# Two pre-activation 1x1 convolutions on eight cores: the residual addition of units 18 to 29 moved from VectorE to accumulating DMA

### Which function is being tuned?

```python
def _gn(v, G=32, eps=1e-5):
    B_, H_, W_, C_ = v.shape
    g = v.reshape(B_, H_, W_, G, C_ // G)
    m = jnp.mean(g, axis=(1, 2, 4), keepdims=True)
    s = jnp.var(g, axis=(1, 2, 4), keepdims=True)
    return ((g - m) / jnp.sqrt(s + eps)).reshape(v.shape)

# x: (8, 64, 128, 512) float32, W: (512, 512), b: (512,)
conv(X, W, b) = jnp.tanh(jnp.einsum('btsd,do->btso', X, W) + b)
x = x + conv(_gn(x), L0_conv_W, L0_conv_b)
x = x + conv(_gn(x), L1_conv_W, L1_conv_b)
return x
```

### What was edited?

For units 18 to 29 (`BY_DMA`) the output is put together in HBM. SyncE stores the residual, chunks 2 to 13 of the ring after layer 0, as soon as layer 0's additions have made it. ScalarE writes the tanh of these units over the residual in the ring, and no longer to PSUM or to the combined sums. GpSimd then issues one transfer of 256 KB for each of the 48 outputs, with `accum_op=ALU.add`, which adds the ring's block into the output. VectorE's 48 additions and SyncE's 12 later stores are gone. The first tanh of unit 18 and the first of GpSimd's transfers wait for all 12 early stores, and GpSimd waits at the end for its 48 transfers. `t1` of a pair is now made between these transfers. What waited for an addition of these units now waits for the tanh.

```diff
+BY_DMA = range(CHUNKS + 2, UNITS - 2)
@@
-        dve_outputs = [output for output in outputs if not by_pool(output[0])]
+        dve_outputs = [output for output in outputs if not by_pool(output[0]) and output[0] not in BY_DMA]
+        dma_outputs = [output for output in outputs if output[0] in BY_DMA]
 
         def sum_made(u, o):
             if by_pool(u):
                 return pool_added, pool_outputs.index((u, o)) + 1
+            if u in BY_DMA:
+                return tanh_done, output_count[u, o]
             return added, dve_outputs.index((u, o)) + 1
@@ def th_of(u, o):
+            if u in BY_DMA:
+                return ring[:, o, chunk_of(u)]
@@ def _(sp):
+            for u in dict.fromkeys(u for u, o in outputs):
+                if u + CHUNKS in BY_DMA:
+                    sp.wait_ge(*sum_made(u, KT - 1))
+                    sp.dma_start(out[u].rearrange("k p t -> p k t"), ring[:, :, u]).then_inc(first_stored, 16)
+
             for u in range(CHUNKS, UNITS):
                 c = chunk_of(u)
+                if u in BY_DMA:
+                    continue
@@
-            sp.wait_ge(stored, 16 * (CHUNKS - 1 + KT - 1 + len(HALF_CHUNKS)))
+            sp.wait_ge(stored, 16 * (CHUNKS - len(BY_DMA) - 1 + KT - 1 + len(HALF_CHUNKS)))
@@ def _(pool):
-            for u in SHARED:
+            def make_t1(u):
                 pool.wait_ge(steps_done, step_count[u - 2, KT - 1, 0])
                 if pair(u):
                     pool.wait_ge(*sum_made(SHARED[pair(u) - 1], 1))
                 for j in range(2):
                     pool.tensor_tensor(t1[:, j], ring[:, j, chunk_of(u + 1)], ring[:, j, chunk_of(u)], ALU.subtract)\
                         .then_inc(t1_ready, 1)
+            pool.wait_ge(first_stored, 16 * len(BY_DMA))
+            for u, o in dma_outputs:
+                pool.wait_ge(tanh_done, output_count[u, o])
+                pool.dma_start(out[chunk_of(u), o], ring[:, o, chunk_of(u)], accum_op=ALU.add).then_inc(dma_added, 16)
+                if u + 2 in SHARED and o == KT - 1:
+                    make_t1(u + 2)
+            pool.wait_ge(dma_added, 16 * len(dma_outputs))
@@ def squash(u, o):
-                    sums_of = th_of(u, o)
+                    sums_of = sum_of(name, o % 2)
@@
+                if (u, o) == dma_outputs[0]:
+                    act.wait_ge(first_stored, 16 * len(BY_DMA))
                 act.activation(th_of(u, o), sums_of, ACT.Tanh, ...)
@@ def add_each(*outputs):
                 for u, o in outputs:
-                    add(u, o)
+                    if u not in BY_DMA:
+                        add(u, o)
```

More of the change, by code:

```diff
@@ L233, in preact_conv_stack @@
         stored = sem("stored")
+        first_stored = sem("first_stored")
+        dma_added = sem("dma_added")
         def layer_of(u):
```

### What does the profiler show before the change?

The page is one execution under the profiler, slowest core; times in us unless marked ns, Lnnn a source line. Parts: engine busy times, 40 slices in busy tenths (PEclk is TensorE's granted clock), DMA queues, the critical chain, the costliest instruction groups (busy, mean ns, idle before and its releaser), DMA issues.

```text
span 368.3 us, 4638 instructions; the slowest of 8 cores (366.5 to 368.3 us)
## 1 busy us (share of the span) xinstructions
PE 362.8 (99%) x1596; PEld 299.1 (81%) x1596; DVE 320.6 (87%) x561; ACT 221.8 (60%) x343; POOL 83.0 (23%) x65
## 2 busy tenths in 40 slices
PE   8998999999999999999999999999999999999996
PEld 6876888888888888888888888888888888888885
DVE  1689899999999999998479879999999999699942
ACT  2559867773686555544535475786855776486532
POOL 0040714000008970005573323300030001300000
PEclk9999999999999999999999999999999999999999
DMA  8999998100000000000000003232063304530093
GB/s 203 317 337 286 331 302 252 28 2 0 1 2 1 0 2 1 0 3 0 0 2 0 0 2 147 81 138 93 0 225 119 114 2 154 189 117 0 0 330 127
DMA packets 19176, 35.96 MB, mean 98 GB/s; under 512 B 1616, under 2 KB 1872, under 8 KB 19152
## 3 DMA queue, kind: packets, MB, share of 16 engines
q1 hardware_dynamic: 19152, 35.66, 29.3%
HBM read 18.88 MB, written 16.78 MB: 97 GB/s over the span
## 4 chain that ended last, share of the span: by engine, by line
PE 90%; DMA 3%; SPq 3%; ACT 2%; issue 0%; DVE 0%; ACTq 0%
PE acc L540 30%; PE acc L541 30%; PE acc L542 30%; DMA ring<-x 3%; SPq L408 3%; ACT unused_terms L572 1%; ACT early_sums L647 1%; PE acc L555 0%; PE acc L554 0%; PE acc L553 0%; SPq L414 0%; ACT acc L810 0%; DVE ring L1203 0%; ACTq L571 0%; ACTq L568 0%
## 5 line engine op out<-in xcount | busy, mean ns | idle before, releaser
L540 PE MATMUL acc<-x_parts,w_lo 128*128 128x512 f32 x436 | 169.9, 390 | 1.4 <-ACT early_sums L647 1.3
L542 PE MATMUL acc<-x_parts,w_hi 128*128 128x512 f32 x436 | 169.7, 389 | 0.0
L541 PE MATMUL acc<-x_parts,w_hi 128*128 128x512 f32 x436 | 169.6, 389 | 0.0
L593 ACT ACTIVATE x_parts<-ring,moments 128x512 fp32r<-128x512 f32 x95 | 65.7, 718 | 55.7 <-PE acc L542 39.0
L540 PEld LDWEIGHTS acc<-x_parts,w_lo 128*128 128x128 f32 x436 | 81.9, 188 | 19.5 <-issue 2.2
L542 PEld LDWEIGHTS acc<-x_parts,w_hi 128*128 128x128 f32 x436 | 81.9, 188 | 17.0
L541 PEld LDWEIGHTS acc<-x_parts,w_hi 128*128 128x128 f32 x436 | 81.9, 188 | 16.8
L970 DVE SCALAR_TENSOR_TENSOR x_parts<-ring,moments,x_parts 128x512 fp32r<-128x512 f32 x104 | 87.0, 867 | 9.4 <-ACT x_parts L593 7.7
L663 ACT ACTIVATE acc<-acc,bias 128x512 f32<-128x512 f32 x63 | 40.3, 655 | 15.4 <-PE acc L542 15.0
L977 DVE TENSOR_TENSOR ring<-ring,acc 128x512 f32<-128x512 f32 x63 | 40.6, 679 | 9.5 <-ACT acc L663 9.5
L827 DVE BATCH_NORM_STATS2 sum_stats<-ring 128x6 f32<-128x512 f32 x64 | 40.5, 678 | 4.0 <-POOL ring L451 4.0
(11 more groups left out here) (92 smaller groups left out, 326.2 us busy)
## 6 DMA issues: line engine op xcount, KB each, us to landing
ring<-x SPq DMA_DIRECT2D x64, 256.0 KB, 11.7
out<-ring SPq DMA_DIRECT2D x15, 1024.0 KB, 4.8
w_raw<-w SPq DMA_DIRECT2D x8, 256.0 KB, 11.3
out<-ring SPq DMA_DIRECT2D x3, 256.0 KB, 2.1
out<-ring SPq DMA_DIRECT2D x2, 128.0 KB, 1.7
bias<-b SPq DMA_DIRECT2D x1, 4.0 KB, 11.9
```

The costliest lines, as they stand in the source:

```text
L540: pe.matmul(bank, w_of(u, k, o, 1), x_hi(s), start=opens(u, k), stop=False)
L541: pe.matmul(bank, w_of(u, k, o, 0), x_lo(s), start=False, stop=False)
L542: pe.matmul(bank, w_of(u, k, o, 0), x_hi(s), start=False, stop=closes(u, k)).then_inc(steps_done, 1)
L593: act.activation(x_hi(slots[u, k]), ring[:, k, chunk_of(u)], ACT.Identity, bias=moments[:, k, 0, 0:1]).then_inc(hi_ready, 1)
```

### What were the times without the change?

| | |
|---|---|
| time, median of 3 runs | 369.89 us (369.38 to 373.03) |
| the profiled execution: its time, its span on the slowest core | 370.07 us, 368.3 us |
| spans of the 8 cores | 366.5 to 368.3 us |
| TensorE, matmuls | 362.8 us busy, 99% |
| VectorE | 320.6 us busy, 87% |
| ScalarE | 221.8 us busy, 60% |
| GpSimd | 83.0 us busy, 23% |
| DMA | 35.96 MB, queues 29.5% of the 16 engines' span |
| granted TensorE clock | 1.0 on every core |

### Did it help?

The edit cost 6.5% of the run time.

The changed kernel takes 396.27 us against 370.19 us before: slower, ratio 1.0652 (95% interval 1.0618 to 1.0686). Both times are medians of five executions. The ratio stands for some 24 us, while the medians lie 26 us apart.

A forecast was written before the change was run, and what follows sets the result against it. TensorE, busy throughout 240 to 345 us at clock 1.00, was taken as the limit. Gain on the path 0 us and loss 0 us if transfers keep up gave 370.0 us, no change, range 368.8 to 375.0 us.

The forecast's parts named there:

- That VectorE's 48 additions are off the path, so that taking them away gains nothing: VectorE, 240 to 345 us: additions of about 0.68 us each, 33 us in all; TensorE has no gap, gain 0 us.
- The early stores and tanh written to the ring: Twelve 1 MB stores take some 58 us while DMA rests, over before 233 us; releasing PSUM after tanh shortens no wait.
- That the transfers just keep up with the outputs: From 234 us to the end: 48 transfers have about 134 us, 2.8 us each; estimated 2.4 us each, just inside.
- That GpSimd is idle there and has time to issue: GpSimd during the 48 transfers: idle save for the differences of the shared units, so it has time to issue them.
- The rival of a transfer, or its issue, over 2.8 us: GpSimd's queue grows to the end; at 3.2 us each, about 19 us more, 389 us; slower by over 1% 0.28.

### Why was the prediction wrong?

The prediction said 370.0 us, no change, in a range of 368.8 to 375.0 us; the kernel takes 396.27 us. In what follows t1 is the pair of differences that GpSimd makes for two units computed together, and a descriptor is the small record that tells a DMA engine what to move.

**That VectorE's 48 additions are off the path, so that taking them away gains nothing: right.** With four times the room for descriptors, and so with every other part of the change in place, VectorE is busy for 301.3 us in place of 320.6 and the time is 370.33 us against 370.24 us before. The early stores and tanh written to the ring cost nothing either.

**That the transfers just keep up with the outputs: this step failed.** It took the duration of one transfer as the only cost and put it at 2.4 us, twice a plain store's 1.2 us, against 2.8 us available. That size was not too small: an accumulating transfer takes 1.95 us of all 16 DMA engines. What the step left out, and so put at nothing, is that GpSimd needs room in SBUF for the descriptors of all transfers that have not landed. This kernel gives it 1 KB for each partition. With that, GpSimd issues at most three accumulating transfers and then stands still until the last of them has landed, 5 to 6 us later: 8.4 us for three, 2.8 us each, where TensorE makes an output in 2.55 us (in the kernel before, the t1 of two pairs, 16 outputs apart, start at 270.56 and 311.36 us). Among kernels that are otherwise the same, the size of that memory decides the time: 392.91 us with 1 KB and the buffers arranged as for the others, 369.8 us with 2 KB (one execution) and 370.33 us with 4 KB. The Trainium skill, "DMA: Bandwidth & Descriptors", section "SWDGE vs HWDGE vs iDMA", says that the descriptors of a DMA issued by GpSimd are written by GpSimd into rings in a part of SBUF set aside for them. The runs agree with that, as the time follows the size of that part. On the mean not much more than two transfers would be under way (one output in 2.55 us, 5.6 us to land), less than three; but outputs come in bursts (with 4 KB up to six transfers are issued in a row), and as the room came back only with the last landing, three of them took 8.4 us and not the 5.6 us of one. Plain stores of the same size in place of the accumulating ones, with 1 KB, leave the time at 369.57 us: they land in 2.5 us and have 80 packets rather than 144. Which of the two differences matters more is not shown.

**That GpSimd is idle there and has time to issue: wrong, and this is how the queue reached the path.** GpSimd works its list in order, so the differences t1 of a pair of units stood behind transfers that had no room. They came 23 us late (294.06 us, 270.56 us before), and TensorE waited. With t1 made on VectorE and the room still 1 KB, the kernel took 383.54 us (ratio 1.036 in place of 1.065), so about half of the loss goes when t1 leaves the queue. What is left, some 13 us, is the queue's own end: in that run TensorE is done near 365 us, the last three transfers are issued from 372.56 us on, and the core ends at 380.5 us. The two halves do not add up within the changed kernel. There TensorE ends so late, through the waits for t1 and the clock after them, that the queue's own end lies hidden before it.

**The rival of a transfer, or its issue, over 2.8 us: near in size, with the wrong path.** This strongest way to be slower had a queue that grows to the end at 3.2 us for each transfer, 389 us. With t1 off GpSimd the queue does so, at 2.98 us each from first to last. In the changed kernel the end is TensorE's. On the slowest core 9.2 us of its 26.2 us more are TensorE's two waits, and 15.0 us are longer matmul time (377.8 us busy against 362.8) at a lower granted clock. The remaining 2 us fell in the first 50 us (TensorE busy for 45.6 us of them, not 47.6), before the first of the early stores at 75.2 us, where the change does nothing.

**No step spoke of the clock.** It stood at 1.00 in every row before. In TensorE's first wait, of 6.1 us, it fell to 0.50, the lower of the two levels (1.2 GHz). On the slowest core it was back at 1.00 from 302 to 306 us, and then 0.81 of 2.4 GHz, between the two, for all that was left but a few us at 0.50 after the second wait: matmuls start 0.263 us apart and not 0.227. The kernel before, with t1 of one pair made late so that TensorE stands still for 10.9 us and with no transfer of GpSimd's, takes 395 us, 25 us more; at least four cores were at 0.81 after the gap in each of its nine executions, by their mean clocks. So the gap is enough to bring the lower clock, and on the slow cores it costs more than twice its own length. The Trainium skill, "TensorE: Matmul & The Clock Gate", section "Part 1: The HAM clock gate", tells of a limiter of peak current that holds a whole die at 13/16 of the clock while three or more of its cores run dense matmuls. The level agrees, 0.81. What differs is where it shows: TensorE was busy for 99% of the kernel before on its slowest core, and all eight cores had 1.00; and after the gap cores of one die could differ, in all nine executions by pairs (in one, 0.982 on two cores of a die with 0.945 on the other two). The measurement decides here. What decides which cores return to 1.00, and why the level is 0.81, stays open.

**Main cause.** The accumulating transfers found room for at most three at a time in the 1 KB of descriptor memory. GpSimd stood 73.0 us before its issues, t1 behind them came 23 us late, TensorE waited 9.2 us, and its clock stayed at 0.81 afterwards. Doubling that memory, with all else of the change in place, takes the time from 392.91 back to 369.8 us. Even so the change gains nothing, as it frees an engine that was not the limit.

### What carries over to other kernels?

Before moving work to GpSimd's transfers, find out how many the descriptor memory holds, and count a full batch from its first issue to its last landing (here three in 8.4 us), not one transfer's landing (5.6 us). Compare that with how fast the outputs come, in their bursts. In a trace, a wait of several us put down to "issue" ahead of GpSimd's transfers is the sign of full descriptor memory; more memory is the test. Put nothing that another engine needs soon behind such transfers in GpSimd's list. On a kernel that keeps TensorE full on all cores, count a gap of 6 to 11 us at more than its length, because the clock after it can stay at 0.81 for all that is left, as it did here.

### What did the runs show of the hardware?

- An accumulating transfer of 256 KB (128 rows of 2 KB, SBUF to HBM) takes 1.95 us of all 16 DMA engines, 5.6 us to land and 0.88 us of GpSimd to issue; a plain one of the same shape takes 0.70, 2.5 and 0.54 us.
- GpSimd stops at the issue when its descriptor memory has no room, and the trace calls that wait only "issue": 73.0 us in the changed kernel with 1 KB, 27.5 us with 2 KB, 10.0 us with 4 KB.
- With 1 KB at most three such transfers were under way, and GpSimd went on only after the last one had landed (357.6 us landed, 357.86 us next issue).
- One gap of 10.9 us, put into a kernel whose profiled execution stays at 1.00, left the slowest cores at 0.81 from about 307 us to the end at 393 us, with no transfer of GpSimd's.
